# Loads of 1 MB as two halves: runs of 4 KB for each partition in place of 8 KB, in a two-layer graph kernel

## What was changed

For loads of four neighbouring slots, and for own columns, the source in DRAM becomes two blocks one after the other, each with 4 KB for every partition; the places in SBUF stay. The planner and the order of loads are the same.

```diff
+PIECE = 2 * CELL
...
-    own_d = nc.dram_tensor("adj_own", [PIECES, P, PIECE_K * OWN], f32, kind="ExternalInput").ap()
+    own_d = nc.dram_tensor("adj_own", [PIECES, PIECE_K * OWN // PIECE, P, PIECE], f32, kind="ExternalInput").ap()
...
-                if len(load.slots) > 1 and load.slots[1] - load.slots[0] == 1:
+                if len(load.slots) == 4 and load.slots[1] - load.slots[0] == 1:
+                    src = adj_d[firsts[turn] * P * CELL:firsts[turn + 1] * P * CELL].rearrange("(h p e) -> p h e", p=P, e=PIECE)
+                    dst = flat[:, load.slots[0] * CELL:(load.slots[-1] + 1) * CELL].rearrange("p (h e) -> p h e", e=PIECE)
+                elif len(load.slots) > 1 and load.slots[1] - load.slots[0] == 1:
                     src = src.rearrange("p c e -> p (c e)")
                     dst = flat[:, load.slots[0] * CELL:(load.slots[-1] + 1) * CELL]
...
-                        sp.dma_start(own[:, p * PIECE_K:(p + 1) * PIECE_K], own_d[p].rearrange("p (k i) -> p k i", i=OWN))\
+                        sp.dma_start(flat[:, p * PIECE_K * OWN:(p + 1) * PIECE_K * OWN].rearrange("p (h e) -> p h e", e=PIECE),
+                                     own_d[p].rearrange("h p e -> p h e"))\
                           .then_inc(own_in[p], 16)
...
+    def laid(cells, load):
+
+        taken = [cells[cell] for cell in load.cells]
+        if len(taken) == 4 and load.slots[1] - load.slots[0] == 1:
+            return np.concatenate([np.stack(taken[h:h + 2], axis=1).reshape(-1) for h in (0, 2)])
+        return np.stack(taken, axis=1).reshape(-1)
...
-            "adj_cells": np.concatenate([np.stack([cells[cell] for cell in x.cells], axis=1).reshape(-1) for x in loads]),
-            "adj_own": np.ascontiguousarray(own).reshape(PIECES, P, PIECE_K * OWN),
+            "adj_cells": np.concatenate([laid(cells, load) for load in loads]),
+            "adj_own": np.ascontiguousarray(np.ascontiguousarray(own).reshape(PIECES, P, -1, PIECE).transpose(0, 2, 1, 3)),
```

## The computation

```python
h = relu(layernorm(x))
a = adj + eye(n); d = rsqrt(sum(a, axis=1))
x = x + (d[:, None] * a * d[None, :]) @ (h @ W0) + b0
h = relu(layernorm(x))
weights = where(adj < 1, exp(-(1/adj - 1)**2 / (2 * 0.5**2)), 0)
x = x + weights @ (h @ W1 + b1)
```

## Where the time went without the edit

| what | value |
|---|---|
| time, median of 3 | 364.92 us (363.42 to 366.16) |
| profiled execution, its own time | 364.87 us |
| its span, slowest core (of 356.7 to 363.3) | 363.3 us |
| busy: TensorE, VectorE, ScalarE | 90%, 65%, 43% |
| DMA moved, mean rate | 82.61 MB, 227 GB/s |
| DMA packets; under 8 KB | 23081; 17936 |
| loads of cells of 1024 KB / 768 / 512 / 256 KB | 33 / 9 / 23 / 59 |
| loads of own columns of 1024 KB | 8 |
| chain of waits: TensorE, DMA, VectorE | 53%, 29%, 8% |

### Profiler output for the unedited kernel

One profiled execution on the slowest core, in us unless ns is written; L12 is line 12 of the kernel. 1 busy time (PEld: TensorE's weight loads), 2 busy tenths in 40 slices (PEclk: granted clock), 3 DMA queues, 4 the chain that ended last, 5 costly groups with the idle time before them and its releaser, 6 DMA issues.

```text
span 363.3 us, 4676 instructions; the slowest of 8 cores (356.7 to 363.3 us)
## 1 busy us (share of the span) xinstructions
PE 325.8 (90%) x1136; PEld 194.0 (53%) x1136; DVE 237.1 (65%) x375; ACT 157.1 (43%) x359; POOL 13.6 (4%) x20
## 2 busy tenths in 40 slices
PE   5993892969699799999999979999998999999996
PEld 2883531534265366646556447567554676655642
DVE  0398948778788887559998379895333685644430
ACT  3244210303021312303070976393879959899200
POOL 1000000000000000000000000000050222000000
PEclk9998796998989989999999988999999999999999
DMA  7999999999999999999992989816994111000000
GB/s 174 331 344 345 328 342 336 346 335 340 336 334 343 320 316 333 296 312 322 292 247 69 268 274 289 268 61 204 287 350 172 60 58 29 2 1 1 2 0 29
DMA packets 23081, 82.61 MB, mean 227 GB/s; under 512 B 2448, under 2 KB 2960, under 8 KB 17936
## 3 DMA queue, kind: packets, MB, share of 16 engines
q1 hardware_dynamic: 22048, 81.27, 69.7%
q10 hardware_dynamic: 1008, 1.05, 1.0%
HBM read 82.05 MB, written 0.26 MB: 227 GB/s over the span
## 4 chain that ended last, share of the span: by engine, by line
PE 53%; DMA 29%; DVE 8%; issue 4%; ACT 2%; SPq 2%; DVEq 0%; ACTq 0%
DMA store<-adj_cells 28%; PE bank L502 18%; PE bank L507 11%; PE bank L576 8%; DVE row_part L768 3%; PE bank L521 3%; PE bank L567 2%; PE bank L553 2%; PE bank L547 2%; PE bank L559 2%; PE bank L441 2%; SPq L419 2%; PE bank L453 1%; DVE own_sum L846 1%; DVE col_sum L814 1%
## 5 line engine op out<-in xcount | busy, mean ns | idle before, releaser
L502 PE MATMUL bank<-store,support 128*128 128x512 f32 x308 | 145.3, 614 | 14.0 <-DMA store<-adj_cells 11.1
L502 PEld LDWEIGHTS bank<-store,support 128*128 128x128 f32 x308 | 59.3, 197 | 77.2 <-issue 76.1
L507 PE MATMUL bank<-store,support 128*128 128x256 f32 x280 | 72.0, 407 | 8.7 <-ACT support L639 5.1
L507 PEld LDWEIGHTS bank<-store,support 128*128 128x128 f32 x280 | 56.6, 205 | 26.4 <-issue 19.1
L613 ACT ACTIVATE degree<-bank 128x2 f32<-128x2 f32 (+1 forms) x15 | 2.6, 172 | 135.8 <-PE bank L484 134.1
L768 DVE TENSOR_TENSOR row_part<-row_part,store 128x1024 f32<-128x1024 f32 x37 | 45.3, 1224 | 15.4 <-DMA store<-adj_cells 12.7
L830 DVE TENSOR_TENSOR store<-store 128x1024 f32<-128x1024 f32 x16 | 19.3, 1223 | 17.5 <-ACT store L655 17.3
L521 PE MATMUL bank<-store,support 128*128 128x512 f32 x64 | 28.5, 593 | 1.5 <-ACT support L639 1.5
L576 PE MATMUL bank<-store 128*128 128x512 f32 x64 | 28.5, 592 | 0.0
L846 DVE TENSOR_TENSOR own_sum<-own_sum,store 128x512 f32<-128x512 f32 x30 | 20.7, 691 | 6.3 <-DMA store<-adj_own 3.6
L817 DVE TENSOR_TENSOR col_sum<-col_sum,store 128x256 f32<-128x256 f32 (+3 forms) x32 | 22.7, 709 | 3.3
(11 more groups left out here) (80 smaller groups left out, 292.6 us busy)
## 6 DMA issues: line engine op xcount, KB each, us to landing
store<-adj_cells SPq DMA_DIRECT2D x33, 1024.0 KB, 28.1
store<-adj_cells SPq DMA_DIRECT2D x59, 256.0 KB, 12.4
store<-adj_cells SPq DMA_DIRECT2D x23, 512.0 KB, 12.3
store<-adj_own SPq DMA_DIRECT2D x8, 1024.0 KB, 7.5
store<-adj_cells SPq DMA_DIRECT2D x9, 768.0 KB, 22.0
store<-x_turned SPq DMA_DIRECT2D x8, 256.0 KB, 6.2
store<-x_tiles SPq DMA_DIRECT2D x5, 256.0 KB, 2.5
store<-x_tiles ACTq DMA_DIRECT2D x3, 256.0 KB, 10.3
```

The costliest lines, as they stand in the source:

```text
L502: last = pe.matmul(bank[j][:, :].rearrange("p (h w) -> p h w", w=W), support[:, k, :], cut, start=first, stop=False, skip_group_check=True)
L507: last = pe.matmul(bank[j][:, half], support[:, k, :], store[:, slot, a, :], start=first and n == 0, stop=False, skip_group_check=True)
```

## Measured

Slower: a run takes 0.71% more time than it did.

With the halves the kernel takes 368.02 us (median of four, 367.72 to 368.25) against 364.85 us before (median of four): a ratio of 1.0071, with a 95% interval from 1.0037 to 1.0105. The two medians by themselves lie 3.2 us or 0.9% apart, which the interval holds. The kernel is slower by 0.7%, within the 1% that the forecast held likeliest. The mean span of the eight cores rose from 360.7 to 362.3 us in the profiled executions, that of the slowest core from 363.3 to 366.7 us.

What follows compares the result with a forecast made beforehand. Cell loads were taken to set the pace until about 181 us, later TensorE, apart from a 9.9 us wait for cells. 364.9 + 2 us gave about 367 us; the stated forecast was 366.5 us, range 361.0 to 370.5.

Steps and rivals of the forecast that it cites:

- the 1% that the forecast held likeliest: Whole kernel time: within 1% of the time before, chance 0.54, against 0.18 for faster and 0.28 for slower.
- That the loads set the pace where the change acts: Until about 181 us, waits stand on landing adjacency cells, 33.4 and 28.1 us at a stretch, with all 16 engines full.
- That 41 loads are cut in two, 5248 runs more,: 33 cell loads and 8 own loads of 1 MB go from 128 to 256 runs each, adding 5248 packets.
- A price of 14 ns for a packet, from a line through two stretches,: From 27.65 to 61 and 255 to 272 us, a line gives each packet 14 ns, whatever its size.
- forecast's own two points: 8 KB packets at about 0.385 us (27.65 to 61 us); 2.3 KB packets at about 0.12 us (255 to 272 us).
- That 2 of at most 4.6 us reach the end: Added packets cost at most 4.6 us of queue time; slot waits or TensorE hide part, 2 us reach the end.
- The way to the other side,: Loaded stretches: memory limits, shorter runs spread better, rate up 2 to 3%, about 361 us; faster by over 1%: chance 0.18.

## Looking back

### Why the prediction was right on the time, and where its steps were off

The main cause of the measured outcome is the number of runs: each run costs the DMA engines some time of its own, beside its bytes. From 25 to 125 us, where loads of cells keep all 16 engines full, the three kernels whose cells come in 8 KB runs (the kernel before, the one with only the own columns halved, and the one that holds SyncE back) moved 33.71 MB on average (33.63, 33.76, 33.73). The three whose cells come in 4 KB runs (the change, the one with only the cells halved, and the one whose halves adjoin in DRAM) moved 33.27 MB, 1.3% less. With four runs of 2 KB it was 32.14 MB, 4.7% less, and the kernel took 373.6 us. For the same 33.71 MB, 1600 us of engine time become 1621 us with 3000 runs more, which are the 8 KB packets of this stretch, each cut in two: about 7 ns for a run. The next 6000 runs, down to 2 KB, add 57 us, about 9 ns for each.

The packet records show the same price. Durations of packets in the kernel before:

```
size      most frequent,      mean, 25 to 125 us,   mean, 255 to 272 us,
          in both stretches   8 cores               slowest core
4 B             9 ns               9.0 ns                9.0 ns
2048 B         84 ns              96.7 ns              109.8 ns
4096 B        159 ns             184.2 ns              183.3 ns
8192 B        309 ns             390.2 ns              389.5 ns
```

The most frequent durations lie on one line, 9 ns and 75 ns more for every 2 KB, and they are the same in the kernels with 4 and 2 KB runs. So an 8 KB run that is cut in two costs 318 ns in place of 309 where nothing holds it up. The means lie above this line, by more the longer the packet.

The Trainium skill, "DMA: Bandwidth & Descriptors", section "Why small descriptors are slow (HBM only)", says that every packet costs about three cycles on the engine's inner bus, whatever its size. At the 850 MHz that the page's "Specifications" give for the fabric that would be 3.5 ns, an estimate. The direction agrees with these traces, the size does not (7 to 9 ns), and there the measurement decides; that the price arises on this bus is not shown by any run here. The traces also show a loss at 4 and 2 KB, far above the 512 bytes that "Specifications" names as the least for line rate.

*That the loads set the pace where the change acts* was right. With 4 KB runs for the cells alone the kernel took 367.8 us, with 4 KB runs for the own columns alone 365.4 us, beside 365.2 us before. The loss comes where the queue is full; what the own columns add, issued from 136 us on, is too small to be told from nothing.

*That 41 loads are cut in two, 5248 runs more,* was off by one load: the four slots of one cell load are not neighbours, so 40 loads changed, and the trace has 5120 packets more.

*A price of 14 ns for a packet, from a line through two stretches,* is the step that failed: the price is 7 to 9 ns. The forecast put the mean 8 KB packet of an early stretch and the mean 2.3 KB packet of a late one on one line, and noted that the late ones might be slow for another reason. They were slow for a reason other than their size: 2 KB packets took 109.8 ns on average there, 96.7 ns from 25 to 125 us, and 84 ns most often in both. Loads of a second queue mix into the late stretch; whether they are the reason was not tried. (The forecast's own two points, taken to the byte, give 16 to 17 ns rather than 14, further off still.)

*That 2 of at most 4.6 us reach the end* missed in the other direction. All 5120 runs at 7 to 9 ns over 16 engines are 2.2 to 2.9 us, and no part of it is seen to be absorbed: the first load of own columns was issued 2.4 us later on average over the cores (138.0 us for 135.6), and the time rose by 0.71% or 2.6 us by the ratio, 3.2 us between the medians. With 2 KB runs, 15360 more than before, the same price makes 6.7 to 8.6 us; the first own load came 7.7 us later, and the time rose by 8.1 us between the medians. A price too high by half or more and a discount where none was due made up for each other, so it was in good part luck that the forecast of 366.5 us came within about 1.5 us of the measured 368.0 us.

*The way to the other side,* two shorter runs that spread better over memory and bring 2 to 3% more rate, did not happen: the rate fell, and with halves adjoining in DRAM the kernel took 368.2 us, as with halves 512 KB apart (368.0 us).

*Not the cause,* though the chain of waits after names it for 31% of the span, is SyncE's issue of the loads. Single issues of cells stood as long before (up to 6.6 us, 6.7 us after). With 8 KB runs and SyncE held back, so that a load of 1 MB landed 21.7 us after its issue (22.7 us after the change, 30.4 us in the kernel before), the kernel took 365.6 us (ratio 0.9992 to 1.0040) at the old rate.

What is left open is how the lateness grows on its way. The first 40 MB of a core had landed 1.5 us later on average after the change (124.6 us for 123.2), the first own load was issued 2.4 us later; the rest arises between and was not taken apart. One core of the profiled execution also lost time by itself. The stretches of core 0 after the change, busy times of the engines, then granted clock, DMA share and GB/s:

```profile
145.00:150.00 5.00, 2.45 (x11) 1.69 (x10) 4.14 (x9) 0.00 (x0) 0.00 (x0) 0.94 0.92 283
150.00:155.00 5.00, 5.00 (x14) 3.77 (x14) 4.22 (x11) 3.33 (x14) 0.00 (x0) 0.50 0.59 218
```

TensorE, short of work, was busy 2.45 of 5 us, and in the next 5 us its granted clock was 0.50, the lower level of 1.2 GHz. SyncE, which waits for its products, then issued the next cells at 154.4 us where it had been 148.5 us. This is not what makes the change slower: the other seven cores had a clock of 1.00 in these 5 us, and so had all cores of the kernels with 4 KB cells alone and with adjoining halves, which were as slow (367.8 and 368.2 us).

### What to carry to other kernels

Where a queue keeps all engines full, the length of a run is worth pricing even far above small sizes: here 8 KB to 4 KB cost 1.3% of the rate, and 4 KB to 2 KB another 3.4%, with about three quarters of the bytes in runs that were cut (3000 x 8 KB of 33.7 MB). Price it by the most frequent duration of packets of each size, or by the bytes that a full stretch moves in both forms, not by mean durations of packets of different stretches. And when a chain of waits moves from the landing of loads to their issue, look whether the engines were ever short of work before blaming the issue.

### What had not been expected of the hardware

The price of a run hides in the mean durations of packets and shows in the most frequent ones. By their means a 4 KB packet is cheaper than half of an 8 KB packet (184 against 390 ns in the kernel before), as if short runs paid; and it took 196 ns on average where nearly all were of 4 KB. By the most frequent durations, 159 and 309 ns, two short packets cost 9 ns more than a long one, in every kernel.

The queue's lead, the time from the issue of a load to its landing, shrinks with the runs, but not in proportion: from 25 to 125 us a load of 1 MB landed 30.4 us after its issue with 8 KB runs, 22.7 us with 4 KB and 18.3 us with 2 KB (slowest core of each). At the rates measured that is an estimate of 10.2, 7.5 and 5.9 MB under way.
